# Broadcast loads of scales: one transfer of 2 x 64 partitions, or two of 64

## What was changed

Each scale load is issued as two transfers. Each of them reads one source row and repeats it on 64 partitions. The bytes, the targets and the place in the order of issue are the same. Each transfer adds 16 to the semaphore, so all that wait for a scale load wait for 32 where they waited for 16, and the credits given at the start grow to match.

```diff
             def load_scales(slot, src):
 
-                sp.dma_start(scales[slot], src.unsqueeze(1).to_broadcast([2, BLOCK, ITEM])).then_inc(scales_in[slot], 16)
+                for h in range(2):
+                    sp.dma_start(scales[slot][h * BLOCK:(h + 1) * BLOCK, :],
+                                 src[h:h + 1, :].to_broadcast([BLOCK, ITEM])).then_inc(scales_in[slot], 16)
...
             for i in range(2):
-                sp.dma_start(fscales[:, i, :], gu_scales[i].unsqueeze(1).to_broadcast([2, BLOCK, ITEM])).then_inc(fscales_in, 16)
+                for h in range(2):
+                    sp.dma_start(fscales[h * BLOCK:(h + 1) * BLOCK, i, :],
+                                 gu_scales[i][h:h + 1, :].to_broadcast([BLOCK, ITEM])).then_inc(fscales_in, 16)
...
-                    pool.wait_ge(fscales_in, 32)
+                    pool.wait_ge(fscales_in, 64)
...
-                dve.wait_ge(scales_in[s], uses)
+                dve.wait_ge(scales_in[s], uses * 2)
...
-                                            (wl_ready, 2), (codes_in[0], 16), (codes_in[1], 16), (scales_in[0], 16), (scales_in[1], 16))):
+                                            (wl_ready, 2), (codes_in[0], 16), (codes_in[1], 16), (scales_in[0], 32), (scales_in[1], 32))):
```

## The computation

```python
def dequant_nf4(codes, scales):                      # BLOCK = 64
    out_dim, in_dim = codes.shape
    vals = NF4[codes].reshape(out_dim, in_dim // BLOCK, BLOCK)
    return (vals * scales[:, :, None]).reshape(out_dim, in_dim)
...
x = x + _L0_xattn_ref(_layernorm(x, axis=-1), ctx_4096, ctx_4096)
# in the FFN, on the layer norm of x:
gate = jnp.einsum('bsh,ih->bsi', x, Wg)
up = jnp.einsum('bsh,ih->bsi', x, Wu)
inter = jax.nn.silu(gate) * up
return jnp.einsum('bsi,hi->bsh', inter, Wd)          # added to x
```

## Baseline

| | before |
|---|---|
| time, median of 3 runs | 1600.88 us (1599.01 to 1602.6) |
| profiled execution, span | 1597.2 us |
| TensorE busy (matmul) | 1558.9 us, 98% |
| VectorE busy | 1051.3 us, 66% |
| ScalarE busy | 807.6 us, 51% |
| DMA | 202.73 MB, mean 127 GB/s |
| scale loads | 41 + 22 of 512 KB, and 2 at the start |

### One profiled run, no edit

The page is one execution under the profiler, slowest core; times in us unless marked ns, Lnnn a source line. Parts: engine busy times, 40 slices in busy tenths (PEclk is TensorE's granted clock), DMA queues, the critical chain, the costliest instruction groups (busy, mean ns, idle before and its releaser), DMA issues.

```text
span 1597.2 us, 20530 instructions
## 1 busy us (share of the span) xinstructions
PE 1558.9 (98%) x7296; PEld 1296.5 (81%) x7296; DVE 1051.3 (66%) x1118; ACT 807.6 (51%) x869; POOL 73.1 (5%) x107
## 2 busy tenths in 40 slices
PE   3999999999999999999999999999999999999999
PEld 3888888888888888888888888888778888888887
DVE  2999878888888888888888888875422224422221
ACT  3688756666566666556556566645311114211110
POOL 1444200000000000000000000000000000000000
PEclk8999999999999999999999999999999999999999
DMA  4444233323333333323323333326564433433440
GB/s 158 153 164 158 107 109 119 130 102 114 108 114 109 107 108 113 103 96 118 111 101 112 108 114 111 105 96 227 196 248 148 148 114 133 148 128 119 148 146 28
DMA packets 94429, 202.73 MB, mean 127 GB/s; under 512 B 5571, under 2 KB 50627, under 8 KB 90563
## 3 DMA queue, kind: packets, MB, share of 16 engines
q1 hardware_dynamic: 94402, 202.40, 36.8%
HBM read 150.99 MB, written 51.38 MB: 127 GB/s over the span
## 4 chain that ended last, share of the span: by engine, by line
PE 89%; DVE 4%; DMA 3%; issue 1%; SPq 1%; ACT 1%; DVEq 1%; POOL 0%; ACTq 0%; POOLq 0%
PE bank L1000 20%; PE bank L1001 20%; PE bank L999 20%; PE bank L1052 8%; PE bank L1053 8%; PE bank L1054 8%; DMA F<-in_x 2%; PE bank L950 1%; DVE bn L751 1%; PE bank L977 1%; DMA F<-inter_scratch 1%; DVE F L781 1%; DVE R L809 1%; DVEq L754 1%; SPq L389 1%
## 5 line engine op out<-in xcount | busy, mean ns | idle before, releaser
L540 ACT ACTIVATE F<-F 128x1024 f32<-128x1024 bf16 x504 | 491.2, 1048 | 130.5 <-DVE F L718 124.0
L999 PE MATMUL bank<-R 128*128 128x512 f32 x1376 | 535.5, 389 | 0.0
L1001 PE MATMUL bank<-R 128*128 128x512 f32 x1376 | 535.3, 389 | 0.0
L1000 PE MATMUL bank<-R 128*128 128x512 f32 x1376 | 535.3, 389 | 0.0
L999 PEld LDWEIGHTS bank<-R 128*128 128x128 f32 x1376 | 258.3, 188 | 53.9 <-DVE R L741 0.2
L1000 PEld LDWEIGHTS bank<-R 128*128 128x128 f32 x1376 | 258.3, 188 | 53.6
L1001 PEld LDWEIGHTS bank<-R 128*128 128x128 f32 x1376 | 258.3, 188 | 53.5
L663 ACT CAST R<-F 128x2816 fp32r<-128x2816 f32 x30 | 76.8, 2559 | 347.4 <-PE bank L1058 321.7
L1052 PE MATMUL bank<-R 128*128 128x512 f32 x642 | 250.0, 389 | 2.5 <-DVE R L898 2.5
L1053 PE MATMUL bank<-R 128*128 128x512 f32 x642 | 249.8, 389 | 0.0
L1054 PE MATMUL bank<-R 128*128 128x512 f32 x642 | 249.7, 389 | 0.0
(11 more groups left out here) (83 smaller groups left out, 1135.0 us busy)
## 6 DMA issues: line engine op xcount, KB each, us to landing
F<-inter_scratch SPq DMA_DIRECT2D x30, 1408.0 KB, 7.3
inter_scratch<-F SPq DMA_DIRECT2D x84, 256.0 KB, 13.7
F<-in_gu_codes SPq DMA_DIRECT2D x41, 512.0 KB, 13.2
F<-in_gu_scales SPq DMA_DIRECT2D x41, 512.0 KB
F<-in_d_codes SPq DMA_DIRECT2D x22, 512.0 KB, 14.1
F<-in_d_scales SPq DMA_DIRECT2D x22, 512.0 KB
wd_scratch<-F SPq DMA_DIRECT2D x22, 512.0 KB, 13.4
F<-in_x SPq DMA_DIRECT2D x16, 512.0 KB, 3.5
```

Of the source, the lines that this page charges most:

```text
L540: nc.scalar.activation(lines[q % LR], code7[s], ACT.Copy, bias=offset, scale=slope).then_inc(line_ready, 1)
L999: pe.matmul(dst, hi, xh[:, tb, t, :], start=(t == 0), stop=False)
L1000: pe.matmul(dst, hi, xl[:, tb, t, :], start=False, stop=False)
L1001: i = pe.matmul(dst, lo, xh[:, tb, t, :], start=False, stop=(t == HT - 1))
```

## Measured

Run time went down by 1.2%.

| | before | after |
|---|---|---|
| time, median | 1599.95 us (1597.95 to 1602.6, 4 runs) | 1581.6 us (1580.75 to 1582.08, 4 runs) |
| profiled execution, span | 1597.2 us | 1580.0 us |
| TensorE busy (matmul) | 1558.9 us, 98% | 1557.7 us, 99% |
| mean granted clock | 0.994 | 0.999 |

The ratio after to before is 0.9884, with an interval of 0.9868 to 0.99: 18.35 us less by the medians, 16 to 21 us by the interval.

The account below looks back on a forecast made before the run. The prediction took TensorE to bound the kernel from about 200 us to the end. At the start, 16.8 us from the chain and 2.0 us from faster matmuls made 18.8 us off 1600.9: 1582.5 us, range 1578 to 1589.

Parts of the forecast that it names:

- The load's own shape sets the number of engines: Scale loads at the start: as many engines as outermost entries, two before at 52 GB/s, all 16 with 64 partitions.
- The rival of the prediction: Scale loads at the start: each one-row transfer on one engine, 20 us backlog doubles, about 1621 us; slower had 0.05.
- The third x would land by 18.1 us: Load behind the first two scale loads: lands 17.6 us earlier or more, as those take an estimated 2.5 us.
- the sum: Whole kernel: 16.8 us from the chain's move and 2.0 us from TensorE's matmuls, together 18.8 us of 1600.9.
- The move of the chain: Softmax product at the start: moves from 38.68 to 21.87 us, when TensorE's transposes end, 16.8 us earlier.
- The clock: TensorE's four matmuls after the softmax product: no long idle before them, so 1.72 instead of 3.75 us, 2.0 us gained.
- Little is given back: Turns behind the start: they run at an even pace of ten microseconds, so little of the 18.8 us is lost.
- The later loads cost and bring nothing that could be shown: From 400 to 1100 us: scales arrive in time, and sixty more issues on the SyncE queue cost nothing that shows.

## Afterwards

### Why the prediction was right

**The main cause.** The kernel became faster because the two scale loads at its start no longer lie on two DMA engines ahead of the third x load. With those two loads alone split the kernel took 1581.9 us; with all the others split and those two whole it took 1598.64; before, it took 1600.32. The third statistics began at 17.53 us instead of 35.69, and VectorE's wait for that x fell from 18.99 to 1.66 us.

**The load's own shape sets the number of engines: right.** The prediction took it from a DMA share of 0.13 and 52 GB/s that a load lies on as many engines as its outermost dimension has entries: two for the load of two rows, and all 16 for one with 64 entries. The share rose to 1.03. The rival of the prediction, one engine for each source row, would have made the time about 1621 us. It is excluded twice: the full change, with one row to a transfer, filled all 16 engines; and with each row of the two loads at the start cut into 62 and 2 partitions, or into 61 and 3, again one row to a transfer, the number of engines changed with the cut alone: the share was 0.13 and the time 1601.11 us with 62, 0.06 and 1616.26 us with 61. The prediction's words went too far, though: 62 entries gave two engines and not 16. The counts fit a narrower rule, which agrees with the prediction for 2 and 64: the outermost size is divided evenly, by the largest number up to 16 that divides it. The largest power of two in it would fit these counts as well, but not the transfers of 3 partitions, which lay on three engines by the count of their packets of 4 bytes (16 for the eight transfers of that cut, one for each engine of a transfer; one engine for each would make 8). The Trainium skill states the narrower rule, the largest divisor up to 16, on the page DMA: Bandwidth & Descriptors, in the section on why a DMA increments its semaphore by 16 and not by 1 ("picks the largest k ≤ 16 that divides both of those dim sizes", of source and target); by that rule, the traces of the four counts agree, with shares of 1.03, 0.13, 0.13 and 0.06.

**The third x would land by 18.1 us: right, though one size in it was off.** It had landed by 17.53. The estimate gave the two split loads 2.5 us, at 26 GB/s for each of 16 engines. From 10 to 14 us, the stretch that I take to be mostly theirs, the 16 engines moved 245 GB/s at a full share, and at that rate 1,049 KB take an estimated 4.3 us. With 4.3 in place of 2.5 the estimate would have been 19.9 us, so that x was there by 17.53 is in part luck; with the two loads at the start alone split, which leaves the start as it is, the third statistics began at 19.07 us. Neither reached the sum, because the product behind the statistics waited for TensorE's transposes and not for the load (22.30 us, and 22.77 with the two loads alone split).

**The move of the chain, 16.8 us forecast: 16.4 measured.** The softmax product moved from 38.68 to 22.30 us. The transposes that it waits for ended some 0.4 us later than in the kernel before.

**The clock, 2.0 us forecast: right as a size, wrong as a term of the sum.** Out of an idle stretch of 15.54 us, TensorE was granted half the clock (0.52 from 40 to 44 us), and its four matmuls took 3.75 us; without that idle they took 1.88 us. In the kernel before, the chain ran over these matmuls. But VectorE's own path beside them was nearly as long, and it did not shorten: from the softmax product to the next statistics it took 4.46 us before (38.68 to 43.14) and 4.48 after (22.30 to 26.78), whatever TensorE's clock was. In the kernel after, the chain runs over VectorE there. The 24 transposes in which both chains are back on TensorE moved by 16.68 us, 0.3 more than the product. These are the next statistics before, and the transposes before and after:

```profile
43.14 1.28 DVE L751 BATCH_NORM_STATS2 bn<-F 128x6 f32<-128x512 f32 x2
...
53.53 2.62 PE bank L950 x24
...
36.85 2.62 PE bank L954 x24
```

So of the 2.0 us for the clock some 0.3 are seen in these two profiles. A step that becomes faster gains only up to the point where another path beside it is the longer one.

**Little is given back: right.** The move is seen unchanged to the end of the mixer. The first product of the feed-forward network starts in the kernel before, and in the kernel after, at:

```profile
182.47 0.48 PE L999 MATMUL bank<-R 128*128 128x512 f32 x1
```

```profile
165.90 0.48 PE L1003 MATMUL bank<-R 128*128 128x512 f32 x1
```

That is 16.57 us. The first matmul of the main loop of the down projection moved by 16.0 us (1139.6 to 1123.6), the end of the span by 17.2. The last 1.2 us belong mostly to a short wait of TensorE for the split of a tile in the down projection (L1052 on L898), which occurred twice in the profile before and once in the profile after. It came once with the rows cut at 62 partitions, whose time was that of before, and twice with only the later loads split; so it varies, and is no part of the cause. The 18.35 us of the medians lie above the 17.2 of the spans; the interval of 16 to 21 us holds both. The clock may have a part in the rest: of the 19 runs of the kernel before beside the experiments, the two with the lowest mean granted clock (0.990) took 1602.97 and 1603.58 us, the two with the highest (0.995) 1598.2 and 1598.7; the four of the kernel after had 0.999 and took 1580.75 to 1582.08. That is a correlation, and no run separates it. So that the sum of 18.8 us came within 0.5 us of the medians is in part luck: the move of 16.4 us was foreseen, and what came on top was for the most part not the term that the sum had for it.

**The later loads cost and bring nothing that could be shown: right.** The codes landed in 4.3 instead of 13.2 us with only the later loads split, and the time changed by a ratio of 0.9991 with an interval of 0.9981 to 1.0. TensorE was busy in all of the 700 us from 400 to 1100 before the change, so no load was late for it there.

### What to carry to other kernels

Look at the DMA share while an engine waits for a load: a flat share that is a small multiple of one sixteenth can mean that a transfer lies on few engines (here 0.13 and 0.06, for two engines and one), and what is issued behind it can wait there too, though it is spread over all, as the third x did here. Give the outermost dimension of a transfer a size that 16 divides. Issuing a narrow transfer behind what is needed sooner should help as well, but was not tried here. Count only the places where such a wait is on the chain: here two loads of 65 carried the whole gain.

### What the runs showed of the hardware that was not expected

- The narrow transfers held up the issuing queue as well as the engines. With one engine in use the eight issues of the early scale loads took SyncE 32.85 us, with two engines 14.10 us; the whole change issued its four in 2.56 us. The third x, which came next, was not issued before 36.13 us in the first of these.
- Repeating one row of 4 KB from all 16 engines seems to have been slower than loading different rows. In the kernel after, the engines were full through this stretch, by windows of one microsecond:

```profile
9.00:10.00 1.00, 1.00 (x6) 1.00 (x6) 0.26 (x1) 0.97 (x4) 0.00 (x0) 1.00 1.05 406
...
11.00:12.00 1.00, 0.75 (x4) 0.66 (x4) 0.23 (x2) 0.99 (x2) 0.47 (x2) 1.00 1.06 246
12.00:13.00 1.00, 0.00 (x0) 0.00 (x0) 0.69 (x3) 0.98 (x1) 0.28 (x1) 1.00 0.96 221
...
17.00:18.00 1.00, 1.00 (x7) 1.00 (x6) 0.47 (x1) 1.00 (x2) 0.62 (x1) 1.00 1.01 406
```

  The last columns are granted clock, DMA share and GB/s. In the stretch in which the scale loads should pass the rate is 221 to 266 GB/s, about 15 for each engine, and 406 ahead of it and behind it; on two engines the same loads moved 26 GB/s for each. The trace does not tell the packets of the loads apart there, and why the rate fell was not tested.
